# Gating of a two-expert mixture moved, tile by tile, into the attention steps ahead of it

### What is the reference?

```python
x = x + xattn(layernorm(x), ctx)                 # 16 heads of 16
x = x + attn(layernorm(x))                       # ternary weights, 8-bit activations
# mixture of experts
xn = (x - mu) * rsqrt(var + eps) * gamma + beta
probs = softmax(xn @ gate_w)                     # 8 experts
w, idx = top_k(probs, 2)
w = w / sum(w)
cw = sum(w[..., None] * one_hot(idx, E), axis=2)
h = gelu(xn @ w1[e] + b1[e])                     # 256 -> 1024
out_e = h @ w2[e] + b2[e]                        # 1024 -> 256
x = residual + sum over e of cw[:, e] * out_e    # residual is the normalised input of this layer, x
```

### What does the change do?

Gating leaves its place behind the attention. Tiles 0 to 6 are normalised in steps 9 to 17 (ScalarE scales, GpSimd applies gamma and beta), tiles 0 to 3 are transposed and multiplied with the gate in steps 10, 12, 14 and 16, tiles 4 and 5 in step 17, and tiles 6 and 7 after the last step; VectorE keeps each tile's logits. The experts are chosen from the logits rather than from the softmax, first for tiles 0 to 6 and then for tile 7. The weights come from the difference of the two best logits, an exponential on ScalarE and a power on GpSimd. Ranks are summed in two parts. The chain of small VectorE operations behind the ranks loses some links, the token numbers go into the one-hot places (10 of the 16 built by VectorE, 6 by GpSimd), and rows and residual base are stored in two and three parts.

```diff
+ROWS_AT = [9, 11, 13, 15, 15, 16, 17]
+GATED_AT = [10, 12, 14, 16]
+VECTOR_PLACES = 10
...
@@ sync
-            sp.wait_ge(row_copied, T)
-            sp.wait_ge(cw_ready, 1)
-            sp.dma_start(rows.rearrange("(t p) r -> p t r", p=P), xr[:]).then_inc(rows_stored, 16)
-            sp.wait_ge(base_ready, T)
-            sp.dma_start(out_rows.rearrange("(t p) d -> p t d", p=P), x_sb[:]).then_inc(base_stored, 16)
...
+            store_base(0, 3)
+            store_base(3, T - 1)
+            store_rows(0, T - 1, 1)
+            sp.wait_ge(xr_ready, 1)
+            store_rows(T - 1, T, 2)
+            store_base(T - 1, T)
...
@@ gpsimd
+                pool.wait_ge(ln2_r, u + 1)
+                pool.tensor_scalar(norm_bias[:, u:u + 1], mv[:, 2, u, 0:1], r2[:, 1, u:u + 1], -1.0, ALU.mult, ALU.mult)
+                pool.tensor_scalar(base_f[:, 0, u:u + 1], r2[:, 0, u:u + 1], 1.0, None, ALU.add)
+                pool.tensor_scalar(base_f[:, 1, u:u + 1], mv[:, 2, u, 0:1], r2[:, 0, u:u + 1], -1.0,
+                                   ALU.mult, ALU.mult).then_inc(factors_ready, 1)
+
+            def expert_rows(u):
+
+                pool.wait_ge(normed, u + 1)
+                pool.wait_ge(rows_ready, 16 * 8)
+                pool.tensor_tensor(xr[:, u, 0:D], xr[:, u, 0:D], gamma_row[:], ALU.mult).then_inc(row_scaled, 1)
+                pool.wait_ge(row_scaled, u + 1)
+                pool.tensor_tensor(xr[:, u, 0:D], xr[:, u, 0:D], beta_row[:], ALU.add).then_inc(row_ready, 1)
...
             def step(i):
+                if i >= LAST - 1:
+                    for u in range(T - 1):
+                        if ROWS_AT[u] == i:
+                            expert_rows(u)
...
+                if i < LAST - 1 and i in ROWS_AT:
+                    expert_rows(ROWS_AT.index(i))
...
+            shares(0, T - 1, 1)
+            shares(T - 1, T, 2)
+            pool.wait_ge(place_ready, 1)
+            for n in range(VECTOR_PLACES, TOPK * T):
+                last = pool.tensor_scalar(place_oh[:, n, :], place_no[:], flat_slot[:, n:n + 1], token_1[:, n % T:n % T + 1],
+                                          ALU.is_equal, ALU.mult)
+                if n % 3 == 0:
+                    last.then_inc(pool_places_ready, 1)
             pool.wait_ge(source_ready, 1)
-            pool.wait_ge(rows_stored, 16)
+            pool.wait_ge(rows_stored, 16 * 2)
...
@@ tensor
+            def gate_transposes(u):
+
+                if u < T - 1:
+                    pe.wait_ge(row_ready, u + 1)
+                else:
+                    pe.wait_ge(xr_ready, 1)
+                after(pe, gtr_copied, u)
+                for k in range(KC):
+                    last = transpose(bank_k[:, k * P:(k + 1) * P], xr[:, u, k * P:(k + 1) * P], ident[:])
+                last.then_inc(gtr_done, 1)
+                put["gates"] += 1
+
+            def gate_products(u):
+                pe.wait_ge(gtr_copied, u + 1)
+                after(pe, st.o_ready, min(GATED_AT[min(u, 3)] - 1, LAST))
+                for k in range(KC):
+                    last = pe.matmul(logit_place(u), oT[:, k, :], gate_sb[:, k, :], start=(k == 0), stop=(k == KC - 1))
+                last.then_inc(logit_done, 1)
...
+                if i in GATED_AT:
+                    gate_transposes(GATED_AT.index(i))
+                if i == STEPS - 1:
+                    for u in (4, 5):
+                        gate_transposes(u)
+                        gate_products(u)
...
@@ vector
+            def keep_logits(u):
+                dve.wait_ge(logit_done, u + 1)
+                dve.tensor_copy(logits[:, u, :], logit_place(u)).then_inc(logits_kept, 1)
...
-            dve.wait_ge(own.oints_ready, T)
-            expert_norms(0)
-            with dve.Fori(1, T // 2) as r:
-                expert_norms(r)
...
+            best(0, 0, w)
+            dve.wait_ge(ln2_r, T)
+            dve.wait_ge(x_read, 1)
+            dve.scalar_tensor_tensor(xr[:, w, 0:D], xr[:, w, 0:D], r2[:, 1, w:T], beta_row[:],
+                                     ALU.mult, ALU.add).then_inc(xr_ready, 1)
+            chosen(0, 0, w)
+            best(1, 0, w)
+            chosen(1, 0, w)
+            both(0, w)
+            keep_logits(w)
+            dve.wait_ge(logits_kept, T)
+            best(0, w, T)
+            chosen(0, w, T)
+            best(1, w, T)
+            chosen(1, w, T)
+            both(w, T)
...
-            for n in range(N):
-                last = dve.tensor_scalar(place_oh[:, n, :], place_no[:], flat_slot[:, n:n + 1], None, ALU.is_equal)
-                if n % 4 == 3:
+            for n in range(VECTOR_PLACES):
+                last = dve.tensor_scalar(place_oh[:, n, :], place_no[:], flat_slot[:, n:n + 1], token_1[:, n % T:n % T + 1],
+                                         ALU.is_equal, ALU.mult)
+                if n % 5 == 4:
                     last.then_inc(places_ready, 1)
...
@@ scalar
+            def normed_rows(u):
+                act.wait_ge(factors_ready, u + 1)
+                act.activation(xr[:, u, 0:D], x_sb[:, u], ACT.Identity, scale=r2[:, 1, u:u + 1],
+                               bias=norm_bias[:, u:u + 1]).then_inc(normed, 1)
+                residual_base(u)
+
+            def gate_columns(u):
+                act.wait_ge(gtr_done, u + 1)
+                after(act, logit_done, u)
+                copy(oT[:].rearrange("p a b -> p (a b)"), bank_k[:, 0:D]).then_inc(gtr_copied, 1)
...
+                if i in GATED_AT:
+                    gate_columns(GATED_AT.index(i))
                 if 1 <= i <= LAST:
                     copy_probs(i - 1, 1)
+                if i == STEPS - 1:
+                    gate_columns(4)
+                    gate_columns(5)
+                if i in ROWS_AT:
+                    for v in range(T - 1):
+                        if ROWS_AT[v] == i:
+                            normed_rows(v)
```

More of the change, by code:

```diff
@@ L175, in program @@
         neg_half = sb("neg_half", [P, 2, T])
+        neg_one = sb("neg_one", [P, T])
         warm = sb("warm", [P, 1])
@@ L236, in program @@
         w2_lane = x_sb[:].rearrange("p t d -> p (t d)").rearrange("p (c d) -> p c d", d=D)
-        gp = reuse(T, E)
-        gp2 = reuse(T, E)
+        logits = sb("logits", [P, T, E])
+        others = kb[:].rearrange("p k o s -> p (k o s)")[:, 2 * D - T * E:2 * D].rearrange("p (t e) -> p t e", e=E)
+        cw = reuse(2, T, E)
+        share = reuse(3, T)
+        norm_bias = sb("norm_bias", [P, T])
         eq = reuse(T, E)
@@ L244, in program @@
         slots = reuse(T, E)
+        picks = reuse(2, T, E)
         slot_f = reuse(2, T)
@@ L299, in program @@
         ln1_ve, ln1_r, ln2_ve, ln2_r, both1 = (sem(n) for n in ("ln1_ve", "ln1_r", "ln2_ve", "ln2_r", "both1"))
-        c_chain, g_pair, slot_tile_ready, tile_eq_ready = (
-            sem(n) for n in ("c_chain", "g_pair", "slot_tile_ready", "tile_eq_ready"))
-        g_chain, base_f_ready = sem("g_chain"), sem("base_f_ready")
+        tile_eq_ready = sem("tile_eq_ready")
+        g_chain, factors_ready, p_chain = sem("g_chain"), sem("factors_ready"), sem("p_chain")
+        normed, row_scaled, row_ready, place_ready = (sem(n) for n in ("normed", "row_scaled", "row_ready", "place_ready"))
         base_ready, xr_ready, gtr_done, gtr_copied, logit_done = (
@@ L306, in program @@
         tile_ready, cw_ready, source_ready = sem("tile_ready"), sem("cw_ready"), sem("source_ready")
-        tile_tokens_ready, places_ready, inverse_done = (
-            sem(n) for n in ("tile_tokens_ready", "places_ready", "inverse_done"))
+        pool_places_ready, places_ready, inverse_done = (
+            sem(n) for n in ("pool_places_ready", "places_ready", "inverse_done"))
         base_stored, rows_stored, slot_e_ready = (sem(n) for n in ("base_stored", "rows_stored", "slot_e_ready"))
@@ L317, in program, with logit_place @@
         ht_done = [sem("ht_done0"), sem("ht_done1")]
-        x_read, row_copied = sem("x_read"), sem("row_copied")
+        x_read, logits_kept = sem("x_read"), sem("logits_kept")
         picked_ready = sem("picked_ready")
+        def logit_place(u):
+            return (bank_o[:, 288:288 + E] if u < 4 else (bank_v, bank_tr, bank_s[0], bank_s[1])[u - 4][:, 0:E])
         block = stack.enter_context(nc.Block())
-        CONSTS, TABLES, HEADS_MADE = 17, 9 + LANES, 8
+        CONSTS, TABLES, HEADS_MADE = 18, 9 + LANES, 9
         @block.sync
@@ L353, in _, with store_base, store_rows @@
             sp.dma_start(w2_sb[:, E - 1], w2[E - 1].rearrange("(c p) d -> p c d", p=P)).then_inc(w_ready, 16)
-            sp.wait_ge(row_copied, T)
-            sp.wait_ge(cw_ready, 1)
-            sp.dma_start(rows.rearrange("(t p) r -> p t r", p=P), xr[:]).then_inc(rows_stored, 16)
-            sp.wait_ge(base_ready, T)
-            sp.dma_start(out_rows.rearrange("(t p) d -> p t d", p=P), x_sb[:]).then_inc(base_stored, 16)
-            sp.wait_ge(base_stored, 16)
+            def store_base(lo, hi):
```

(190 more changed lines are left out.)

33 lines of the change are left out of this document (7 added, 26 removed).

### What does the profiler show before the change?

The page is one execution under the profiler, slowest core; times in us unless marked ns, Lnnn a source line. Parts: engine busy times, 40 slices in busy tenths (PEclk is TensorE's granted clock), DMA queues, the critical chain, the costliest instruction groups (busy, mean ns, idle before and its releaser), DMA issues.

```text
span 381.9 us, 8720 instructions
## 1 busy us (share of the span) xinstructions
PE 311.5 (82%) x2859; PEld 196.5 (51%) x2860; DVE 226.9 (59%) x548; ACT 167.4 (44%) x322; POOL 173.6 (45%) x225
## 2 busy tenths in 40 slices
PE   2888879989787876539157999999999999999980
PEld 2766557757575544318122555555555555555550
DVE  2478937787698987654774444555545555544410
ACT  2345775866757765213421333333433334443330
POOL 4026436282748633220044266665565655456411
PEclk9999999999999989555568999999999999999996
DMA  8917057195390300000164235444434445444310
GB/s 246 206 46 232 6 202 253 42 312 215 95 344 6 112 3 1 2 0 0 47 198 161 71 97 109 110 119 123 104 98 98 108 108 135 120 100 97 85 23 0
DMA packets 26104, 42.32 MB, mean 111 GB/s; under 512 B 2902, under 2 KB 20188, under 8 KB 26076
## 3 DMA queue, kind: packets, MB, share of 16 engines
q0 software_dynamic: 7680, 17.92, 19.4%
q10 hardware_dynamic: 10544, 16.78, 13.0%
q1 hardware_dynamic: 7852, 7.26, 7.0%
HBM read 37.71 MB, written 4.75 MB: 111 GB/s over the span
## 4 chain that ended last, share of the span: by engine, by line
PE 62%; DVE 21%; issue 5%; ACT 5%; DMA 2%; POOL 2%; POOLq 0%; ACTq 0%; DVEq 0%; SPq 0%
PE score_banks L936 19%; PE bank_o L959 18%; PE bank_p L599 7%; PE bank_tr L599 4%; PE bank_o L733 3%; PE score_banks L691 2%; PE bank_k L880 2%; DVE rmax L1018 2%; DVE probs L1025 2%; ACT ziT L1436 2%; DMA ctx_sb<-in_ctx 1%; DVE kb L1011 1%; PE bank_v L641 1%; DVE amax L1123 1%; DVE zi L1137 1%
## 5 line engine op out<-in xcount | busy, mean ns | idle before, releaser
L1436 ACT ACTIVATE x_sb<-w_sb 128x1024 f32 x40 | 42.3, 1059 | 111.8 <-PE bank_o L962 100.9
L936 PE MATMUL score_banks<-w_sb,wproj 128*64 x160 | 74.6, 610 | 1.3 <-DVE wproj L1379 0.8
L939 PE MATMUL score_banks<-xr,wproj 128*64 128x512 f32 x160 | 74.6, 610 | 0.0
L959 PE MATMUL bank_o<-w_sb,pT 128*64 x320 | 72.4, 379 | 0.9 <-issue 0.9
L962 PE MATMUL bank_o<-x_sb,pT 128*64 128x256 f32 x320 | 72.4, 379 | 0.0
L1365 DVE TENSOR_TENSOR probs<-score_banks,b_rows 128x512 f32<-128x512 f32 x40 | 27.7, 692 | 55.7 <-PE score_banks L939 55.7
L584 POOL DMA_INDIRECT out<-wproj,target_i x20 | 32.2, 1609 | 61.8 <-DVE wproj L1389 45.9
L959 PEld LDWEIGHTS bank_o<-w_sb,pT 128*64 128x64 f32 x320 | 43.8, 137 | 32.0 <-issue 11.9
L962 PEld LDWEIGHTS bank_o<-x_sb,pT 128*64 128x64 f32 x320 | 43.8, 137 | 0.0
L599 PE MATMUL bank_p<-ident,probs 128*128 128x128 f32 x288 | 43.7, 287 | 0.0
L936 PEld LDWEIGHTS score_banks<-w_sb,wproj 128*64 128x64 f32 x160 | 20.6, 139 | 40.2 <-issue 40.2
(11 more groups left out here) (226 smaller groups left out, 559.6 us busy)
## 6 DMA issues: line engine op xcount, KB each, us to landing
w_sb<-in_L_ffn_w ACTq DMA_DIRECT2D x15, 1024.0 KB, 7.5
rows<-xr SPq DMA_DIRECT2D x1, 1056.0 KB, 5.5
ctx_sb<-in_ctx SPq DMA_DIRECT2D x16, 64.0 KB, 3.5
w_sb<-in_L_ffn_w SPq DMA_DIRECT2D x1, 1024.0 KB, 7.5
out<-x_sb SPq DMA_DIRECT2D x1, 1024.0 KB, 7.7
x_sb<-in_x SPq DMA_DIRECT2D x1, 640.0 KB, 6.4
wproj<-rows,source_i POOLq DMA_INDIRECT x20, 2.9
b_rows<-in_L_ffn_b,slot_e_i POOLq DMA_INDIRECT x20, 4.4
```

The costliest lines, as they stand in the source:

```text
L936: pe.matmul(bank_s[half][0:BLOCK, :], xgT[:, k, 0:BLOCK], w1_sb[:, at(e, 1), k, cols].rearrange("p e f -> p (e f)"), start=(k == 0), stop= ...
L939: last = pe.matmul(bank_s[half][BLOCK:P, :], xgT[:, k, BLOCK:P], w1_lane[:, k, cols], start=(k == 0), stop=(k == KC - 1))
L959: pe.matmul(bank_o[0:BLOCK, 0:D], gT[:, c, 0:BLOCK], w2_sb[:, at(e, 1), c, :].rearrange("p e d -> p (e d)"), start=(c == 0), stop=(c == FC ...
L1436: return act.activation(dst, src, ACT.Copy)
```

### How long did it take before?

| | |
|---|---|
| time, median of 3 runs | 383.6 us (381.72 to 389.87) |
| the profiled execution | 383.67 us, span 381.9 us |
| busy share of the span | PE 82%, PEld 51%, DVE 59%, ACT 44%, POOL 45% |
| chain that ended last, by engine | PE 62%, DVE 21%, issue 5%, ACT 5%, DMA 2%, POOL 2% |
| mean granted TensorE clock | 0.924 |

### Faster or slower?

The edit cost 1.0% of the run time.

The changed kernel takes 386.26 us (median; 385.18 to 388.95) against 383.6 us before: a ratio of 1.0101, with a 95% interval of 1.0066 to 1.0135. Both medians are of seven runs; the ratio leaves out the slow ones among them, so it isn't quite that of the two medians. The kernel is slower by about 1%: outside the range of 368 to 380 us that was forecast, and in the class "within 2%", to which the prediction gave 0.23. The profiled execution took 385.18 us with a span of 383.4 us (before 383.67 and 381.9).

The account below looks back on a forecast made before the run. No engine was held to be at its limit between the last tile's moments and the first expert matmul, only one serial chain. 383.6 - 15 gained + 5 given back = 373.6 us; predicted 373.5, between 368 and 380.

Parts of the forecast that it names:

- serial chain between attention and experts: From the last tile's moments to the first expert matmul, 34.4 us; gather issued 15 us behind the moments, not 30.1, gaining about 15.
- gather, warming matmuls and experts: Behind the gating chain, up to the kernel's end: these were to keep their lengths, so no gain or loss.
- The choice for tile 7: Behind the last tile's logits: ten VectorE operations of about 0.22 us with 0.03 us between them, 2.5 us.
- the ranks and links: Behind the choice of experts: the ranks and the small operations following them were put at about 3.4 us.
- The last tile's gating: Behind the moments: tile 7's root, normalisation, transpose and copy, and gate product, about 4.4 us, while VectorE chooses for tiles 0 to 6.
- six places given to GpSimd: Behind the ranks: the forecast counted 2.0 us for the ten places (3.19 us for sixteen) and nothing for these six.
- 5 us given back in the attention: Added gating work mostly fills idle time: 4 us lost on steps 9 to 17, 1 us on the last step.
- The way to the other side: In the attention: each inserted tile adds a GpSimd-ScalarE-TensorE round, about 2.5 us over seven tiles; about 388 us, no separate chance.

### Why was the prediction wrong?

**The cause.** The changed kernel is slower because TensorE, which takes its work in order, was made to wait inside the attention for rows that GpSimd finishes late (waits of 1.09, 2.26 and 1.81 us at the gating of tiles 0, 1 and 2), and because its granted clock fell from 2.4 to 1.2 GHz behind the second and third wait. The attention ended 15.3 us later (the last tile's moments, its mean and variance, came at 182.12 instead of 166.80 us), more than the 12.9 us that the change took out of the chain from these moments to the first gather of the experts' rows. With the gating moved to later steps and all work kept, the kernel took 375.28 us instead of 386.26; with the waits kept but filled by idle matmuls, which held the clock, 378.44 us. So of the 11 us that the later gating gives back, holding the clock alone gives back 7.8. The other 3.2 us go to the waits by the medians; how sharp that split is stays open, because the runs of the two kernels overlap and the filled kernel also keeps the full clock longer (to about 160 us against 148).

**Right: the serial chain between attention and experts.** The prediction held that no engine is at its limit there, so that what leaves the chain is gained. Moments to gather went from 30.07 to 17.16 us. The forecast was 15 us, so this term was 2.2 us too optimistic. That gather, warming matmuls and experts would keep their lengths held within 0.9 us. The choice for tile 7 (2.2 us against 2.5) and the ranks and links (3.0 us against 3.4) were well sized. The last tile's gating took 5.25 us against 4.4: its normalisation waited about 0.6 us behind VectorE's choice for the other tiles (root ready at 183.96 us, operation at 184.61). And the six places given to GpSimd had no price in the sum: 5.43 us, 0.9 each, against 0.23 each in VectorE's run of ten; VectorE stood 1.43 us until the inversion was done. The Trainium skill, in "GPSIMD Engine Reference" (Elementwise — side-by-side cycle accounting), gives about 2.6 cycles an element on GpSimd for one on VectorE, for an operation on two tensors. The trace agrees that GpSimd is the slower engine, and shows a larger ratio in time for this comparison of one tensor with scalars, 0.9 to 0.23 us.

**Right for the work, wrong for the sum: 5 us given back in the attention.** The prediction put 4 us on the steps and 1 us on the last one, for added work that mostly fills idle time. With the waits out of the way, by gating later, the attention ends 5.75 us later than before, which is close. But the agreement is in part luck: that kernel's granted clock falls at about 148 us, the old one's for good at about 154, and the forecast held no clock. Of the 5.75 us, 2.7 are there when VectorE starts the maxima of step 15 (152.41 against 149.68 us), and 3.0 come behind it. How they fall on ScalarE, GpSimd, TensorE and the clock was not measured apart.

**The step that failed.** It is the term of 5 us that the attention was to lose, which measured 15.3 us. The prediction sized the insertion by busy time ("about 1 us of TensorE work, 1.4 us of ScalarE and nearly 2 us of GpSimd for each tile") and wrote that "the engines run in order", but didn't ask when a row comes and when the queue of TensorE gets to it. The row of tile 1 is the last thing in GpSimd's step 11, and TensorE asks for it early in its step 12, ahead of the second half of that step's scores: the row was there at 124.2 us, and TensorE had stood since 122.0. Behind this wait came the half clock, the larger part of the loss. The way to the other side that the prediction named, a full round from GpSimd to ScalarE to TensorE that each tile adds, about 388 us, is the mechanism seen in part, and 386.26 us is near its price. That nearness is luck, for the terms were others: three waits of 5.2 us in all rather than seven of 2.5, and a clock that wasn't in the sum. The prediction gave 0.07 to being slower by over 2%.

**The clock wasn't in the sum.** The trace of the kernel before showed it: full to 140 us, half from about 154 to 197 us, with a dip to 0.50 at 140 behind 1.72 us of idle TensorE that it came back from. So a pause could cost the clock in this stretch, and the change put pauses into it. The Trainium skill says in "TensorE: Matmul & The Clock Gate" (What's actually happening) that "the default state is throttled, and activity releases the throttle". The traces agree: 1.00 at 122 to 124 us while TensorE stood idle, 0.66 and then 0.50 behind it, and 1.00 from 122 to 160 us with the pauses filled. But not every pause cost the clock: it stayed at 1.00 behind the first wait of 1.09 us, and with the later gating it held for some 6 us behind a pause of 2.07 us (to 142.00 us) before it fell at about 148. What decides between them the runs don't show.

### What carries over to other kernels?

Work moved into the idle time of a pipeline isn't priced by its busy time but by the moment its input is ready against the moment its consumer's in-order queue reaches it: leave a whole step of slack between a producer at the end of one engine's step and a consumer early in another's next step. Here one line, gating tiles 0 to 2 one or two steps later, was the difference between 1% slower and 2.2% faster. Where a stretch lives on TensorE's full clock, count what a pause there does to the matmuls behind it; in this kernel holding the clock alone gave back 7.8 of the 11 us.

### What did the runs show of the hardware?

Idle matmuls ahead of a wait can pay for themselves: twenty of 128 by 512 in bf16, in three places, held the granted clock at 1.00 to about 160 us and gained 7.8 us, though the first two rows came no earlier. A 128 by 128 fp16 comparison with two scalar operands took GpSimd 0.79 to 1.10 us and VectorE 0.23 us of a run of ten. Moving six of sixteen to GpSimd to shorten the run seems to have gained nothing: by an estimate from these numbers, six more would have kept VectorE 1.4 us longer, and it stood 1.43 us waiting for GpSimd's. No run with all sixteen on VectorE was made.
